# Decoder kernel: the down products of the grouped FFN in three pieces, each placed behind a group of transposes

## The chip, the cores and the metric

One core of a Trainium2 chip runs the whole kernel. The metric is the device time of one launch in microseconds (us); lower is better. TensorE is written PE, VectorE DVE, ScalarE ACT, GpSimd POOL, and SyncE's DMA queue SP.

## What is computed

A two-layer decoder over 64 sequences of 64 tokens with 256 channels (4096 rows). Each layer adds a mixer, a cross-attention and an FFN to the residual, each on a layer-normed input. The change lies in the last of these, the grouped FFN of the second layer; cut from the reference:

```python
scores = softmax(x @ gate_w.T)                       # 64 experts, top 8 kept
flat = w_e[:, inv_map]                               # 8 groups of 8
scalar = flat.sum(-1)                                # one weight per group
soft = softmax(where(flat == 0, NEG_INF, flat))
xg = x[:, None, :] + einsum('ngi,ghi->ngh', soft, mask_up_w)
g = einsum('ngh,gih->ngi', xg, gate_proj_w)          # 8 groups x 176
u = einsum('ngh,gih->ngi', xg, up_proj_w)
a = silu(g) * u
d = einsum('ngi,ghi->ngh', a, down_proj_w)           # 1408 -> 256
y = einsum('ng,ngh->nh', scalar, d)
```

## The kernel before

The 4096 rows are 32 tiles of 128; a block is two tiles (`TB = 2`, `NBLK = 16`), numbered n = 0 to 15. The program has stages: `s1`, `s2`, `s3` (first layer's mixer, cross-attention, router), `shared` and `experts` (its mixture of experts), then the second layer's `s4` (time mixing, RWKV style, with scans on DVE), `s5` (cross-attention) and `s6` (the grouped FFN). While `s6` works on block n, `s5` and `s4` work on blocks n+1 and n+2 or so. From about 1100 us on, these three stages are all there is.

Each stage has one generator per engine (`pe_s6`, `dve_s6`, `act_s6` and so on), cut into pieces by `yield`. The function `weave` merges the pieces of all stages into one instruction stream per engine. It orders them by a table of numbers (`START` for a block's start, `TURNS` for the n-th piece of a block on an engine), so the order is written out by hand. Each engine then executes its stream strictly in order, and waits on semaphores where an input or a buffer is not ready.

The tile i of a block in `s6`, on PE: for each of the 8 groups g, a short product with 32 rows (line 2027) and two products with 128 rows (L2035) make the gate and up halves `u{i}{g}` in a PSUM bank. ACT takes the Silu (L2161), DVE multiplies it by the up half and by the group's weight and writes the activation `AG` (L2131, step `ag{i}{g}`). PE transposes `AG` in eleven 128-column chunks, in three groups `at{i}0`, `at{i}1`, `at{i}2` of 4, 4 and 3 (L2046), ACT copies each group from PSUM to `AT` (L2168), and eleven products `AT` by `WD` (L2056) accumulate in the bank `d{i}`. DVE adds it to the residual `X` (L2136, step `x{i}`), and the tile is stored.

In the order table the first tile's three groups of transposes and its products stand around a piece of `s5`: the back-transposes of attention for a tile, L1772, whose result DVE divides (L1824, L1826) and POOL adds to `X` (L1887); DVE's layer-norm statistics (L451 to L458, L849), POOL's power (L920) and ACT's normalisation (L913) follow, and PE's transposes L1978 open the next block of `s6`. The second tile's groups stand around a piece of `s4` (L1528, the key, value and receptance products) and around L2005, the product of the next block's group weights. DVE and ACT turn L2005's result into the block's soft weights (L2099 to L2106, Exp at L2153, L2109 to L2117), which PE transposes (L2013) and DVE copies (L2123) for the next block's L2027.

Eight PSUM banks are shared out in rings; `s6` has banks 4 to 7. `bank.take` hands out the next bank of the ring, `bank.empty` is the wait for the last reader of the bank, `bank.made` and `bank.full` are its filling. An f32 product or transpose is two instructions in the trace (x22 for eleven products); the streams listed below count it once.

Of the kernel before, what the change touches and what calls it, by code (L numbers as in the profile page):

```python
# [224 lines left out]
def build(nc, t, out):  # L225
    ctx = ExitStack()
    with ctx:
# [3 lines left out]
        def sem(name):  # L231
            return ctx.enter_context(nc.semaphore(name))

        def steps(name, lanes, names):
            return Steps([sem(f"{name}_{i}") for i in range(lanes)], names)
# [3 lines left out]
        for g, names in GROUPS.items():  # L239
            col = 0  # L240
            for n in names:
# [24 lines left out]
        bank = Banks([ctx.enter_context(nc.psum_tensor(f"ps{i}", [P, 512], F32)) for i in range(8)],  # L266
                     [sem(f"full{i}") for i in range(8)],
                     RINGS)
# [22 lines left out]
        WD = BIG[:, 0:2816].rearrange("p (k n) -> p k n", k=11)  # L291
# [33 lines left out]
        l_ffn, l_wd = Loads(sem("l_ffn"), 6), Loads(sem("l_wd"), 2)  # L325
# [9 lines left out]
        for i in range(2):  # L335
            L = Lane(AR[i], 0, small[i])
# [277 lines left out]
        for base in (AR[2], BIG):  # L614
            L, at = Prod(), Lane(base)
# [88 lines left out]
        for i, base in enumerate((AR[2], BIG)):  # L704
            L = Lane(base, 0, small[2 + i])
# [562 lines left out]
        for i in range(2):  # L1268
            L = Lane(AR[i])
# [676 lines left out]
        s6 = []  # L1946
        for i, base_ in enumerate(((AR[2], 0), (BIG, 5632))):
            L = Lane(*base_, small[2 + i])
# [14 lines left out]
        s6v = steps("s6v", 2, "stat aggr var nm mx sb sm rc pn t80 mr0 t81 mr1 we weT gs nz fl fm fs fsum frc so soT "  # L1963
                    + " ".join(" ".join(f"ag{i}{g}" for g in range(8)) + f" x{i}" for i in range(TB)))
        s6a = steps("s6a", 2, "h hT ex fe " + " ".join(" ".join(f"sg{i}{g}" for g in range(8))
                                                     + f" at{i}0 at{i}1 at{i}2" for i in range(TB)))
# [4 lines left out]
        def pe_s6(e, n):  # L1971
            L, k = s6[n % 2], lambda g: ("s6", n, g)
            ps = bank.take("s5", k("T"), s6a, n, "hT")
            e.wait_ge(*s6a.at(n, "h"))
            e.wait_ge(*bank.empty(k("T")))
            for c in range(2):
                for i in range(TB):
                    m = e.transpose(ps[:, c * 256 + i * P:c * 256 + i * P + P], L.h[:, i, c * P:c * P + P], ident)  # L1978
            m.then_inc(*bank.made(k("T")))
            yield  # L1980
            ps = bank.take("s5", k("r"), s6v, n, "sb")
            e.wait_ge(*s6a.at(n, "hT"))
            if n == 0:
                e.wait_ge(*l_ffn.at())
            e.wait_ge(*bank.empty(k("r")))
            for i in range(TB):
                for c in range(2):
                    m = e.matmul(ps[:, 64 * i:64 * i + 64], L.hT[:, c, i * P:i * P + P], GW[:, c, :], start=c == 0,
                                 stop=c == 1, skip_group_check=True)
            m.then_inc(*bank.made(k("r")))  # L1990
            yield
            ps = bank.take("s5", k("we"), s6v, n, "weT")
            e.wait_ge(*s6v.at(n, "we"))
            e.wait_ge(*bank.empty(k("we")))
            for i in range(TB):
                m = e.transpose(ps[0:64, i * P:i * P + P], L.we[:, i, :], ident)
            m.then_inc(*bank.made(k("we")))
            yield
            ps = bank.take("s5", k("f"), s6v, n, "fl")
            e.wait_ge(*s6v.at(n, "weT"))  # L2000
            if n == 0:
                e.wait_ge(*ffv.at(0, "mg7"))
            e.wait_ge(*bank.empty(k("f")))
            for i in range(TB):
                m = e.matmul(ps[:, 64 * i:64 * i + 64], L.soT[:, i * P:i * P + P], PM, start=True, stop=True,  # L2005
                             skip_group_check=True)
            m.then_inc(*bank.made(k("f")))
            yield
            ps = bank.take("s6", k("so"), s6v, n, "soT")
            e.wait_ge(*s6v.at(n, "so"))  # L2010
            e.wait_ge(*bank.empty(k("so")))
            for i in range(TB):
                m = e.transpose(ps[:, i * P:i * P + P], L.so[:, i, :], ident)  # L2013
            m.then_inc(*bank.made(k("so")))
            for i in range(TB):
                ts = slice(i * P, i * P + P)
                for b in range(2):
                    yield
                    if i == 0 and b == 0:
                        e.wait_ge(*s6v.at(n, "soT"))  # L2020
                    for q in range(4):
                        g = 4 * b + q
                        bank.take("s6", k(f"u{i}{g}"), s6v, n, f"ag{i}{g}")
                        e.wait_ge(*bank.empty(k(f"u{i}{g}")))
                    for q in range(4):
                        rows, ps = slice(32 * q, 32 * q + 32), bank.of(k(f"u{i}{4 * b + q}"))
                        e.matmul(ps[:, 0:352], L.soT[rows, ts], MG[rows, b, :], start=True, stop=False,  # L2027
                                 skip_group_check=True)
                    for q in range(4):
                        if q:  # L2030
                            yield
                        g = 4 * b + q
                        ps = bank.of(k(f"u{i}{g}"))
                        for c in range(2):
                            m = e.matmul(ps[:, 0:352], L.hT[:, c, ts], WG[:, c, g * 352:g * 352 + 352], start=False,  # L2035
                                         stop=c == 1, skip_group_check=True)
                        m.then_inc(*bank.made(k(f"u{i}{g}")))
                for c in range(3):
                    yield
                    w = min(4, 11 - 4 * c)  # L2040
                    ps = bank.take("s6", k(f"at{i}{c}"), s6a, n, f"at{i}{c}")
                    e.wait_ge(*s6v.at(n, f"ag{i}{(2, 5, 7)[c]}"))
                    e.wait_ge(*bank.empty(k(f"at{i}{c}")))
                    for q in range(w):
                        c0 = (4 * c + q) * P
                        m = e.transpose(ps[:, q * P:q * P + P], L.AG[:, c0:c0 + P], ident)  # L2046
                    m.then_inc(*bank.made(k(f"at{i}{c}")))
                yield
                ps = bank.take("s6", k(f"d{i}"), s6v, n, f"x{i}")
                if n == 0 and i == 0:  # L2050
                    e.wait_ge(*l_wd.at())
                e.wait_ge(*bank.empty(k(f"d{i}")))
                for q in range(11):
                    if q % 4 == 0:
                        e.wait_ge(*s6a.at(n, f"at{i}{q // 4}"))
                    m = e.matmul(ps[:, 0:256], L.AT[:, q, :], WD[:, q, :], start=q == 0, stop=q == 10, skip_group_check=True)  # L2056
                m.then_inc(*bank.made(k(f"d{i}")))

        def dve_s6(e, n):
            L, k, t0 = s6[n % 2], lambda g: ("s6", n, g), n * TB  # L2060
# [380 lines left out]
```

## Time and profile before

| | us |
|---|---|
| median of 3 runs | 1994.3 (1991.42 to 1996.79) |
| the profiled execution's own time | 1996.22 |
| its span, first to last instruction | 1994.4 |
| PE busy (15824 matmuls) | 1873.4, 94% of the span |
| DVE busy | 1379.2, 69% |
| ACT busy | 1002.6, 50% |
| POOL busy | 620.9, 31% |
| mean granted PE clock | 0.99 of full |

Busy shares are means over unlike stages. What ended the span is told by the chain of waits, which follows the last instruction back to what released it. Idle time of an engine is listed with the instruction before which it fell and the one that ended it.

### The profile page before, as it was taken

The numbers are of one execution on the slowest core, as the hardware profiler recorded it, in microseconds if no ns is written. First come the engines' busy times: TensorE is split into PE (matmuls) and PEld (weight loads), VectorE is DVE, ScalarE is ACT, GpSimd is POOL, SyncE is SP. The second block draws the span as 40 slices with busy tenths as digits, with TensorE's granted clock in tenths as the row PEclk, the third lists the DMA queues.
The fourth block names the chain that finished last, engine by engine and source line by source line (L and its number), as shares of the span: only waits on it lengthen the run. The fifth ranks groups of instructions, "written<-read, shape, count | busy, mean of one in ns | idle before, by whom it ended". The sixth has DMA issues, their size and how long they took to land.

```text
span 1994.4 us, 42066 instructions
## 1 busy us (share of the span) xinstructions
PE 1873.4 (94%) x15824; PEld 1494.6 (75%) x15824; DVE 1379.2 (69%) x3622; ACT 1002.6 (50%) x1984; POOL 620.9 (31%) x991
## 2 busy tenths in 40 slices
PE   6999999999999989999977999999999999999998
PEld 5788888888888779998865666666766666666666
DVE  3677888778878645444688777777667778777732
ACT  1455555545555544444544555554555555555552
POOL 0334343343434640100333333323233323323200
PEclk9999999999999999999998999999999999999999
DMA  6320000011421352323211000000000000000200
GB/s 169 99 84 15 15 28 15 25 30 34 160 69 51 130 201 96 117 92 132 89 54 62 22 22 22 15 9 22 23 22 22 22 5 18 23 28 27 72 6 8
DMA packets 79639, 107.60 MB, mean 54 GB/s; under 512 B 15441, under 2 KB 62545, under 8 KB 79057
## 3 DMA queue, kind: packets, MB, share of 16 engines
q1 hardware_dynamic: 73296, 88.12, 13.9%
q0 software_dynamic: 6144, 16.79, 2.5%
q8 instruction: 130, 2.13, 0.4%
q14 instruction: 69, 0.56, 0.1%
HBM read 63.99 MB, written 40.89 MB: 53 GB/s over the span
## 4 chain that ended last, share of the span: by engine, by line
PE 76%; DVE 11%; ACT 5%; issue 3%; POOL 2%; DMA 2%; SPq 1%; DVEq 0%; ACTq 0%; POOLq 0%
PE ps L2035 16%; PE ps L385 7%; PE ps L1406 6%; PE ps L766 6%; PE ps L823 5%; PE ps L1431 3%; PE ps L2027 3%; PE ps L444 2%; PE ps L1528 2%; PE ps L1738 2%; PE ps L1763 2%; PE ps L783 2%; PE ps L1538 1%; DVE arena L1573 1%; PE ps L796 1%
## 5 line engine op out<-in xcount | busy, mean ns | idle before, releaser
L2035 PE MATMUL ps<-EARLY,BIG 128*128 128x352 f32 x512 | 167.0, 473 | 0.0
L2035 PE MATMUL ps<-EARLY,arena 128*128 128x352 f32 x512 | 166.7, 472 | 0.0
L1406 PE MATMUL ps<-arena 128*128 128x128 f32 x1136 | 140.3, 279 | 10.6 <-DVE arena L1466 3.6
L1406 PEld LDWEIGHTS ps<-arena 128*128 128x128 f32 x1136 | 135.8, 194 | 16.6 <-issue 7.7
L385 PE MATMUL ps<-arena,EARLY 128*128 128x256 f32 x640 | 147.8, 382 | 0.2 <-DVE small L480 0.2
L1657 POOL DMA_INDIRECT arena<-results_by_slot,posi x64 | 63.3, 989 | 268.7 <-DVE X L1610 145.1
L2035 PEld LDWEIGHTS ps<-EARLY,BIG 128*128 128x128 f32 x512 | 94.7, 192 | 64.7 <-issue 22.0
L2035 PEld LDWEIGHTS ps<-EARLY,arena 128*128 128x128 f32 x512 | 94.3, 192 | 64.4 <-issue 21.8
L1486 ACT ACTIVATE arena<-ps,BIG 128x128 f32<-128x128 f32 x304 | 92.7, 367 | 87.8 <-PE ps L1406 86.0
L385 PEld LDWEIGHTS ps<-arena,EARLY 128*128 128x128 f32 x640 | 119.3, 191 | 15.5 <-DVE small L480 0.6
L1264 POOL DMA_INDIRECT rows_by_slot<-staged,posi x64 | 63.2, 987 | 132.0 <-DMA staged<-rows_by_token 107.3
L498 DVE SCALAR_TENSOR_TENSOR arena<-ps,c,arena 128x252 f32<-128x252 f32 (+2 forms) x192 | 91.3, 476 | 6.8
L1845 ACT ACTIVATE arena<-ps 128x512 f32<-128x512 f32 x128 | 66.1, 603 | 57.0 <-PE ps L1752 56.8
L1528 PE MATMUL ps<-arena,w_kvro 128*128 128x256 f32 x384 | 88.9, 390 | 4.2 <-DVE arena L1817 4.2
L2161 ACT ACTIVATE BIG<-ps 128x176 f32<-128x176 f32 x128 | 39.8, 317 | 100.6 <-PE ps L2035 99.6
L1669 POOL TENSOR_SCALAR arena<-arena,om 128x256 f32<-128x256 f32 x96 | 51.9, 554 | 118.4 <-ACT arena L1621 118.4
L2131 DVE SCALAR_TENSOR_TENSOR BIG<-BIG,ps 128x176 f32<-128x176 f32 x128 | 47.1, 389 | 58.1 <-ACT BIG L2161 58.1
L1528 PEld LDWEIGHTS ps<-arena,w_kvro 128*128 128x128 f32 x384 | 73.5, 195 | 16.9 <-issue 5.8
L1460 DVE TENSOR_TENSOR arena<-arena 128x256 f32<-128x256 f32 x76 | 31.6, 423 | 77.8 <-ACT arena L1486 76.8
L1817 DVE TENSOR_REDUCE arena<-ps 128x8 f32<-128x512 f32 x128 | 79.4, 683 | 5.3 <-PE ps L1738 5.2
L1431 PE MATMUL ps<-BIG,arena 128*128 x304 | 73.1, 384 | 9.3 <-DVE arena L1460 7.8
L2131 DVE SCALAR_TENSOR_TENSOR arena<-arena,ps 128x176 f32<-128x176 f32 x128 | 46.6, 389 | 50.4 <-ACT arena L2161 50.4
(413 smaller groups left out, 4679.0 us busy)
## 6 DMA issues: line engine op xcount, KB each, us to landing
arena<-rows_by_slot SPq DMA_DIRECT2D x38, 256.0 KB, 2.8
results_by_slot<-arena SPq DMA_DIRECT2D x38, 256.0 KB, 2.1
rows_by_slot<-zrow SPq DMA_DIRECT2D x3, 2304.0 KB, 16.0
X<-in_x SPq DMA_DIRECT2D x8, 512.0 KB, 6.6
rows_by_token<-BIG SPq DMA_DIRECT2D x16, 256.0 KB, 3.2
columns_by_block<-BIG SPq DMA_DIRECT2D x16, 256.0 KB, 3.4
staged<-rows_by_token SPq DMA_DIRECT2D x16, 256.0 KB, 3.0
arena<-columns_by_block SPq DMA_DIRECT2D x16, 256.0 KB, 3.0
```

Source lines behind the costliest of these rows:

```text
L385: m = e.matmul(ps[:, f * 256:f * 256 + 256], w_in[:, c, c0 + f * P:c0 + f * P + P], L.hT[:, c, :], start=c == 0, stop=c == 1, skip_group_c ...
L498: m = e.scalar_tensor_tensor(c3[:, :, d:64], s3[:, :, 0:64 - d], convw[:, f, 3 - d:4 - d], c3[:, :, d:64], ALU.mult, ALU.add)
L766: m = e.matmul(ps[:, f * 256:f * 256 + 256], Aw[:, c, (2 * g + f) * P:(2 * g + f) * P + P], L.hT[:, c, :], start=c == 0, stop=c == 1, skip ...
L823: m = e.matmul(ps[:, 0:256], L.qT[:, q, i * P:i * P + P], Bw[:, q, :], start=q == 0, stop=q == 7, skip_group_check=True)
L1406: m = e.matmul(ps[:, f * P:f * P + P], L.W[q][:, w:w + P], src[:, q, c * P:c * P + P], start=c == 0, stop=c == 1, skip_group_check=True)
L1431: m = e.matmul(ps[:, 0:256], L.z[:, q, c * P:c * P + P], BIG[:, bass.ds(pe_reg[ex.A.j0 + 2 * n + q] + (3584 + c * 1792), 256)], start=c == ...
L1486: m = e.activation(dst[:, q, c * P:c * P + P], bank.of(k(f"{name}{q}"))[:, c * P:c * P + P], func, bias=BIG[:, bass.ds(act_reg[ex.A.j0 + 2 ...
L1528: m = e.matmul(ps[:, f * 256:f * 256 + 256], kvro[:, j, c, f * P:f * P + P], L.mx[j][:, c, :, :], start=c == 0, stop=c == 1, skip_group_ch ...
L1817: e.tensor_reduce(L.hq[:, i, :, 2 * q:2 * q + 2, 8], bank.of(k(f"s{i}{q}"))[:, :].rearrange("p (g k l) -> p g k l", g=4, k=2), AX, ALU.max ...
L1845: e.activation(L.PT[:, q, :, :, :], bank.of(k(f"w{i}{q}"))[:, :].rearrange("p (b g n) -> p b g n", b=2, g=4), ACT.Exp, scale=8.0 ** -0.5). ...
L2035: m = e.matmul(ps[:, 0:352], L.hT[:, c, ts], WG[:, c, g * 352:g * 352 + 352], start=False, stop=c == 1, skip_group_check=True)
L2131: e.scalar_tensor_tensor(L.AG[:, g * 176:g * 176 + 176], L.sg[:, g % 4, :], L.s8[0][:, 8 * i + g:8 * i + g + 1], bank.of(k(f"u{i}{g}"))[:, ...
```

## The change

The eleven down products of a tile are cut into pieces of 4, 4 and 3. The first four now stand in the piece of the second group of transposes, behind them; the next four in the piece of the third group, behind them; the last three alone in the piece that held all eleven. Each piece waits for ACT's copy of its own group. The PSUM bank `d{i}` is taken behind the first group of transposes, where before it was taken last, so in the ring it now comes second of the four: the second group's transposes go to the bank after it, which one later group of the gate and up products has used. The tables `START` and `TURNS` and the number of pieces are the same.

```diff
+                def down(first, last):
+                    e.wait_ge(*s6a.at(n, f"at{i}{first // 4}"))
+                    for q in range(first, last):
+                        m = e.matmul(bank.of(k(f"d{i}"))[:, 0:256], L.AT[:, q, :], WD[:, q, :], start=q == 0, stop=q == 10,
+                                     skip_group_check=True)
+                    return m
+
                 for c in range(3):
                     yield
...
                     m.then_inc(*bank.made(k(f"at{i}{c}")))
-                yield
-                ps = bank.take("s6", k(f"d{i}"), s6v, n, f"x{i}")
-                if n == 0 and i == 0:
-                    e.wait_ge(*l_wd.at())
-                e.wait_ge(*bank.empty(k(f"d{i}")))
-                for q in range(11):
-                    if q % 4 == 0:
-                        e.wait_ge(*s6a.at(n, f"at{i}{q // 4}"))
-                    m = e.matmul(ps[:, 0:256], L.AT[:, q, :], WD[:, q, :], start=q == 0, stop=q == 10, skip_group_check=True)
-                m.then_inc(*bank.made(k(f"d{i}")))
+                    if c == 0:
+                        bank.take("s6", k(f"d{i}"), s6v, n, f"x{i}")
+                        if n == 0 and i == 0:
+                            e.wait_ge(*l_wd.at())
+                        e.wait_ge(*bank.empty(k(f"d{i}")))
+                    else:
+                        down(4 * c - 4, 4 * c)
+                yield
+                down(8, 11).then_inc(*bank.made(k(f"d{i}")))
```

What it moves in PE's stream at a block's first tile (the difference of the two streams; before, L2046 is the transposes and L2056 the products; in the changed file these are L2053 and L2041, and all other lines named keep their numbers up to L2035):

```order
 L1763 MATMUL ps<-arena 32x256 x8
-L2046 MATMUL ps<-c,BIG 128x128 x8
-L1772 MATMUL ps<-c,arena 128x128 x4
-L2046 MATMUL ps<-c,BIG 128x128 x3
-L2056 MATMUL ps<-BIG 128x256 x11
+L2053 MATMUL ps<-c,BIG 128x128 x8
+L2041 MATMUL ps<-BIG 128x256 x4
+L1772 MATMUL ps<-c,arena 128x128 x4
+L2053 MATMUL ps<-c,BIG 128x128 x3
+L2041 MATMUL ps<-BIG 128x256 x7
 L1978 MATMUL ps<-c,arena 128x128 x4
```

Four products now stand ahead of `s5`'s transposes L1772, and seven instead of eleven behind the third group.

In PE's stream at a block's second tile:

```order
-L2046 MATMUL ps<-c,arena 128x128 x4
+L2053 MATMUL ps<-c,arena 128x128 x4
 L1528 MATMUL ps<-arena,w_kvro 128x256 x12
 L2005 MATMUL ps<-EARLY,BIG 128x64 x2
-L2046 MATMUL ps<-c,arena 128x128 x7
-L2056 MATMUL ps<-BIG,arena 128x256 x11
+L2053 MATMUL ps<-c,arena 128x128 x4
+L2041 MATMUL ps<-BIG,arena 128x256 x4
+L2053 MATMUL ps<-c,arena 128x128 x3
+L2041 MATMUL ps<-BIG,arena 128x256 x7
 L2013 MATMUL ps<-c,BIG 128x128 x2
```

Four products now stand between the second and the third group of transposes; nothing of another stage is passed.

ACT's stream there, before (the changed kernel has the same rows in the same order, with L2174 for L2168 and L2159 for L2153):

```order
L1630 ACTIVATE arena<-arena 128x8x64
L1632 ACTIVATE arena<-ps 128x512
L2168 ACTIVATE arena<-ps 128x512
L2168 ACTIVATE arena<-ps 128x384
L1635 ACTIVATE arena<-arena 128x8x64
L1638 ACTIVATE arena<-arena 128x512
L1640 ACTIVATE arena<-arena 128x512
L2153 ACTIVATE BIG<-BIG 128x128
```

The copies of the second and third group (L2168) stand ahead of four activations of other work, the last of which is the Exp L2153.

## Rows read from the trace of the kernel before

**Rows 1.** The page's part 4, chain that ended last: share of the span by engine
```profile
PE 76%; DVE 11%; ACT 5%; issue 3%; POOL 2%; DMA 2%; SPq 1%; DVEq 0%; ACTq 0%; POOLq 0%
```
**Rows 2.** Waits of PE, 1120 to 1994 us: us in total, times, longest us
```profile
PE ps L2027 <- DVE X L2136: 22.5, 15, 1.6
PE ps L1978 <- ACT arena L913: 3.7, 7, 0.6
PE ps L1978 <- ACT BIG L913: 3.7, 7, 0.5
PE ps L2013 <- DVE BIG L2117: 3.5, 7, 0.6
PE ps L2013 <- DVE arena L2117: 2.8, 6, 0.5
```
**Rows 3.** Groups of instructions: op, count | busy us, mean ns | PE idle before, us
```profile
L2056 PE MATMUL ps<-BIG,arena 128*128 128x256 f32 x352 | 78.6, 380 | 0.0
```
**Rows 4.** Timeline of PE, a first tile: start us, us, line, count [idle before]
```profile
1529.12 1.09 PE L2046 MATMUL ps<-c,BIG 128*128 128x128 f32 x8
1530.05 0.60 PE L1772 MATMUL ps<-c,arena 128*128 128x128 f32 x4
1530.48 0.49 PE L2046 MATMUL ps<-c,BIG 128*128 128x128 f32 x3
1530.81 4.91 PE L2056 MATMUL ps<-BIG 128*128 128x256 f32 x22
1536.25 0.66 PE L1978 MATMUL ps<-c,arena 128*128 128x128 f32 x4 [0.52 <-ACT arena L913]
```
**Rows 5.** Timeline of ACT at the same place
```profile
1529.26 0.60 ACT L1850 ACTIVATE arena<-ps 128x512 f32<-128x512 f32 x1 [1.15 <-PE ps L1763]
1529.81 1.69 ACT L2168 ACTIVATE BIG<-ps 128x512 f32<-128x512 f32 x3
```
**Rows 6.** Chain of waits behind L1772: start us, us, what
```profile
1530.69 0.37 DVE small L1824
...
1532.56 0.77 DVE small L451 x2
...
1535.11 1.10 ACT arena L913 x2
```
**Rows 7.** Timeline of PE, a second tile
```profile
1502.54 0.93 PE L2046 MATMUL ps<-c,arena 128*128 128x128 f32 x7
1503.31 4.92 PE L2056 MATMUL ps<-BIG,arena 128*128 128x256 f32 x22
1508.72 0.44 PE L2013 MATMUL ps<-c,BIG 128*128 128x128 f32 x2 [0.49 <-DVE BIG L2117]
1509.08 1.15 PE L1752 MATMUL ps<-arena 32*128 32x256 f32 x16
1511.85 0.87 PE L2027 MATMUL ps<-BIG 32*128 32x352 f32 x8 [1.62 <-DVE X L2136]
```
**Rows 8.** Chain of waits at the same place
```profile
1503.85 0.87 ACT arena L2168 x2
1504.72 0.52 ACT arena L1635
...
1506.34 0.21 ACT BIG L2153
...
1507.18 1.48 DVE BIG L2117 x4
```
**Rows 9.** Timeline of PE: L2027 in three other blocks
```profile
1391.84 1.56 PE L2027 MATMUL ps<-BIG 32*128 32x352 f32 x8 [1.62 <-DVE X L2136]
...
1452.54 1.27 PE L2027 MATMUL ps<-BIG,arena 32*128 32x352 f32 x8 [1.62 <-DVE X L2136]
...
1627.18 1.56 PE L2027 MATMUL ps<-BIG 32*128 32x352 f32 x8 [1.65 <-DVE X L2136]
```
**Rows 10.** A stretch: us, PE, PEld, DVE, ACT, POOL busy (count), PEclk, DMA share, GB/s
```profile
1392.00:1396.00 4.00, 4.00 (x13) 1.92 (x14) 3.93 (x5) 0.30 (x1) 1.65 (x1) 0.50 0.00 0
```
**Rows 11.** Timeline of DVE where the second set of gathers starts
```profile
1768.02 2.05 DVE L1554 SCALAR_TENSOR_TENSOR X<-arena,pAB,X 128x256 f32<-128x256 f32 x4 [1.20 <-DMA arena<-results_by_slot,posi]
```
**Rows 12.** Who ended PE's idle time before L2046: us, times
```profile
  DVE BIG L2131: 0.4, 2
```

## The prediction

> **What bounds the kernel.** I read the chain of waits first. PE has 76% of it and DVE 11% [rows 1], so time is lost where PE's in-order stream is made longer or waits. Next I asked what PE waits for where the grouped FFN runs, from 1120 us on [rows 2]: always the same three places of a block. L1978 waits for ACT's L913 14 times, L2013 for DVE's L2117 13 times, L2027 for DVE's L2136 15 times. In front of the down products, PE idles 0.0 us in total [rows 3]; in front of the transposes, DVE's activations cost 0.4 us in two places [rows 12]. So ACT's copies are never late for the products: the change has no wait here to fill. The question left is what its new order delays.
>
> The blocks repeat: L2027 comes at 1511.85 [rows 7] and two blocks on at 1627.18 [rows 9], 57.66 us each. I walk through one.
>
> **First tile, PE.** Eight transposes start at 1529.12, L1772 at 1530.05, the third group at 1530.48, the products at 1530.81, and L1978 at 1536.25 after 0.52 us of waiting [rows 4]. The chain of waits runs from L1772 through DVE (1530.69), the statistics (1532.56) and ACT's L913 (1535.11 to 1536.21) into L1978 [rows 6]. Its pieces stand within hundredths of one another: it has no slack. The products lie beside this chain and cost nothing.
>
> Now four products stand ahead of L1772. Their cost: the run of 22 instructions takes 4.91 us, the last one 0.38 [rows 3, 4], so one starts every (4.91 - 0.38) / 21 = 0.216 us and eight take 1.7 us. They also wait for ACT's first copy. ACT is in L1850 until 1529.86 and begins the three copies at 1529.81, 1.69 us for all [rows 5]; the first is done about a third in, at 1530.4. PE would be ready with the transposes at 1530.0 and stands still until 1530.45: 0.5 us with the weight load. L1772 comes 1.7 + 0.5 = 2.2 us late, the whole chain with it, and L1978 starts near 1538.45. PE has the same work, so it ends it only the 0.5 us of standing still later and idles some 2.3 us in place of 0.52. Nothing makes it up: L1978 heads the next block's router and PE's stream is in order. Cost: **2.2 us**; low end 1.7 (no standing still), high end 2.7 (the copy as late again). I take the middle, since rows 5 give it directly.
>
> There are 15 such places: 14 with a wait at L1978 [rows 2] and one near 1927 us with the same chain. One is different: at 1768.02 DVE waited 1.20 us for the gathers [rows 11]. A DVE that comes 2.2 us later pays 1.0 of it there; PE's own L1978 to L1988 then bind a little, and I take 1.3. Sum: 14 x 2.2 + 1.3 = **32.1 us**.
>
> **Second tile, PE and ACT.** The first group lies far ahead, so the copy that the first four products need is there, and PE has no new wait. But the third group's transposes now follow four products. Before, the seven transposes started at 1502.54 [rows 7], and ACT ran both copies from 1503.85 without a gap into L1635 at 1504.72, L1640, and Exp L2153 at 1506.34, whose result makes L2117 at 1507.18 and then L2013 at 1508.72 [rows 7, 8]. ACT is dense there and on the chain. After: the second group ends its issue at 1503.0 (0.93 us for seven with the last one's 0.27: 0.11 each), four products take it to 1504.7, three transposes finish at 1505.2, and the third copy starts at 1505.25. Before it started half-way through the two, near 1504.25. ACT's L1635, L1638, L1640 and L2153 stand behind it in the stream and all come 1.0 us later; so do L2117, L2013, and then L2027, since L2136 follows on DVE. The products themselves end where they did: the last three need the third copy at 1506.9 and it is there at 1505.75. Cost: **1.0 us**, from 0.5 (POOL or DVE bound in between by something I don't see) to 1.5. It falls 13 times, where L2013 waits [rows 2]: **13.0 us**.
>
> The three other second tiles and the last first tile stand in the thinner end of the program, with nothing of the time mixing beside them. The same steps give each something between 0 and 1.0; I take 1.3 us for all of them together (an estimate).
>
> **The other edits** go together. The bank taken second instead of last makes the second group's transposes wait for one later activation of DVE; before, such waits were 0.4 us in all [rows 12], and at 1529 and 1502 the activations are long done: nothing. The weights' and the bank's waits move ahead and are met. The number of instructions of every kind stays, no DMA is added or moved, and no queue is passed but ACT's, counted above. `X` is written by L2136 in the same place of DVE's stream.
>
> **The clock.** In three blocks L2027 took 1.27 to 1.56 us where 0.87 is usual [rows 7, 9], and in one of them the granted clock was 0.50, that is 1.2 for 2.4 GHz [rows 10]. It fell behind L2013 and L1752, the sparsest stretch of the block: PE idles 0.49 and 1.62 us around little work [rows 7]. The next L2027 came 60.70 and 59.31 us later than the one before in two such cases against 57.66 [rows 7, 9]: 1.6 to 3.0 us each, 2 in the mean. The change makes this stretch 1.0 us longer, from 3.6 to 4.6 us. I take three more such falls, 6 us, from 0 to 20.
>
> At the first tile a gap of 2.3 us appears, longer than any of these two. Nearly full work stands on both sides, and with 0.5 us there the clock never fell. From these rows I count none there. The Trainium skill, "TensorE: Matmul & The Clock Gate", Part 4 (PE-mode transpose), says that transposes don't count as PE work for the gate. What follows the gap, L1978 and L1724, is transposes. By that rule the stretch without counted work would be near 3.7 us and the clock would fall there too; that is a rival below. No trace so far has such a gap ahead of transposes, so none shows it either way.
>
> **Sum:** 32.1 + 13.0 + 1.3 + 6 = 52.4 us. The profiled execution took 1996.22 us, so the like of it would take 2048.6; on the median of 1994.3 it is **2046.7 us**, 2.6% slower.
>
> **Rivals.**
> 1. *The clock falls behind the new gap too.* For it: a gap of 2.3 us where 0.49 and 1.62 around some work were enough three times in 13. Against it: dense products until the gap. Price: 14 x 1.6 = 22 us more, 2069. Chance 0.15. (This is what the skill's rule on transposes gives.)
> 2. *Only the first tile counts.* ACT's delay at the second tile may be taken up, if L1588 on DVE, which follows L2117, waits for something else. Against it: the chain goes through ACT. Price: 1994.3 + 32.1 + 1.3 + 3 of clock = 2031. Chance 0.15.
> 3. *No change that can be measured* (0.3%, 6 us, is what a measurement of this kernel tells from none). The chain behind L1772 would have to have 2 us of slack; rows 6 show none. Chance 0.04.
> 4. *Faster.* The pieces fill PE's waits for copies. It needs products that wait inside the run, unseen as idle time; 0.5 us in each of 32 runs would give 16 us, 1978. It decides from the point where a copy ends after its products could start. At 1503.31 the products start with their first copy long there, and 0.216 us per instruction is the same within the run. Chance 0.03. That the change does nothing to the order is excluded by the listed streams.
>
> Forecast 0.63. **Range:** from 2024 (rival 2 at the low end of the first tile's cost, 1.7) to 2074 (rival 1 with some falls longer); outside it, rivals 3 and 4 and the ends. Faster 0.03, same 0.04, slower 0.93.
>
> **What would show it.** In the changed profile: PE idle before the first four products at the first tile, 0.4 to 0.5 us, on ACT's copy; L1772 3.1 us after the first of the eight transposes, where it was 0.93 [rows 4]; the wait at L1978 2.2 to 2.4 us; ACT idle about 1 us before the third copy at the second tile; the wait at L2013 near 1.5 us; 60.9 us per block without a clock fall. Wrong would be: an idle time at L1978 near 0.5, blocks of 57.7 us, or a half clock in most blocks at L1724.

## The result and the profile after

| | before | after |
|---|---|---|
| median, us | 1995.55 (4 runs, 1991.42 to 1998.7) | 2074.27 (4 runs, 2066.04 to 2082.75) |
| ratio | | 1.0379, interval 1.0349 to 1.0409 |
| the profiled execution's own time | 1996.22 | 2077.95 |
| its span | 1994.4 | 2076.1 |
| mean granted PE clock | 0.99 | 0.965 |

The change makes the kernel 3.8% slower. On the 1994.3 us of the prediction the ratio gives 2069.9 us, near the upper end of its range; the median itself, 2074.27, stands at that end. The direction was right; the next tables show that the size was made of other parts. Where a single execution is read below, it is the profiled one, which for the changed kernel is 3.7 us above its median.

The page's part 4, chain that ended last, for the changed kernel (compare [rows 1]):

```profile
PE 81%; DVE 8%; ACT 5%; issue 3%; POOL 1%; DMA 1%; SPq 0%; DVEq 0%; ACTq 0%; POOLq 0%
```

PE's share rose from 76% to 81%. It has the same 15824 instructions but is busy with them for 1925.7 us, where it was 1873.4.

The waits of PE in the changed kernel, 1120 to 2076 us (us in total, times, longest; compare [rows 2]):

```profile
PE ps L2027 <- DVE X L2142: 19.0, 13, 1.5
PE ps L1978 <- ACT BIG L913: 17.7, 8, 2.3
PE ps L1978 <- ACT arena L913: 15.8, 7, 2.3
PE ps L2013 <- DVE BIG L2123: 8.1, 8, 1.1
PE ps L2013 <- DVE arena L2123: 6.9, 7, 1.1
...
PE ps L2041 <- ACT BIG L2174: 2.2, 9, 0.3
...
PE ps L2041 <- ACT arena L2174: 2.0, 8, 0.3
```

L1978 waits 33.5 us in 15 places, where it was 7.4. L2013 waits 15.0 where it was 6.3. A wait that was not there before [rows 3] stands ahead of the products, 0.25 us each time. L2027 waits a little less, 1.46 for 1.62 us.

The first tile of a block, PE's timeline (start us, us, line, count, idle before; compare [rows 4]). In these rows an f32 product is two instructions (x8 for four) and a transpose is one (x8 for eight), unlike what the section on the kernel before says of transposes:

```profile
1562.80 1.09 PE L2053 MATMUL ps<-c,BIG 128*128 128x128 f32 x8
1564.14 2.00 PE L2041 MATMUL ps<-BIG 128*128 128x256 f32 x8 [0.25 <-ACT BIG L2174]
1565.97 0.60 PE L1772 MATMUL ps<-c,arena 128*128 128x128 f32 x4
1566.41 0.49 PE L2053 MATMUL ps<-c,BIG 128*128 128x128 f32 x3
1566.73 3.19 PE L2041 MATMUL ps<-BIG 128*128 128x256 f32 x14
1572.18 0.70 PE L1978 MATMUL ps<-c,arena 128*128 128x128 f32 x4 [2.26 <-ACT arena L913]
1572.67 1.91 PE L1724 MATMUL ps<-c,arena 128*128 128x128 f32 x8
```

From the eight transposes to L1772 it is 1565.97 - 1562.80 = 3.17 us, where it was 0.93: 2.24 us later. The wait at L1978 is 2.26 us. L1724 takes 1.91 us; without a fall of the clock (a stretch in which the granted clock is 0.50, that is 1.2 for 2.4 GHz) it takes 1.04.

The second tile, the chain of waits of the changed kernel (start us, us, what; compare [rows 8]):

```profile
1665.23 0.49 ACT arena L2174
1665.72 0.52 ACT arena L1635
1666.24 0.52 ACT arena L1638
1666.76 0.52 ACT arena L1640
1667.28 0.21 ACT BIG L2159
...
1668.11 1.17 DVE BIG L2123 x4
```

and PE's timeline there, the second group of transposes (compare [rows 7]):

```profile
1662.53 0.61 PE L2053 MATMUL ps<-c,arena 128*128 128x128 f32 x4
```

From the transposes to L1635 it is 1665.72 - 1662.53 = 3.19 us, where it was 1504.72 - 1502.54 = 2.18: 1.0 us later, as foreseen, and the Exp follows without a gap. But DVE's L2123 takes 1.17 us, where it was 1.48.

**What a block costs.** The distance from one L2005 to the next is the length of a block (worked out from the starts of L2005 in the trace). The regular blocks are those of the L2005 of n = 1 to 12, where all three stages are at work. Before, a regular block was 57.64 to 57.66 us without a fall of the clock (58.77 in the one that waits for the gathers [rows 11]); in the changed kernel it is 60.38 in the one regular block that has none, and 64.83 to 64.86 in ten blocks in a row. The clock fell at two places, here in two windows of the changed kernel (length; PE, PEld, DVE, ACT, POOL busy; granted clock; DMA share; GB/s; compare [rows 10]):

```profile
1637.50:1640.90 3.40, 3.40 (x18) 3.34 (x16) 1.34 (x7) 2.55 (x4) 0.89 (x2) 0.50 0.00 0
1671.70:1678.50 6.80, 6.19 (x28) 3.21 (x32) 6.73 (x7) 1.83 (x4) 1.65 (x1) 0.50 0.01 2
```

The first begins 0.5 us into L1978, behind the new gap (call it the first place), the second 9.5 us behind L2005, around L1752 and L2027 (the second place, where the falls of before lie). Beyond the first block, the trace of before has 3 such stretches, all at the second place, and that of after 23: 11 at the first and 12 at the second. (In the first block every kernel here has one more, 3 to 5 us behind its L2005; it is not counted.)

**Where the 81.7 us between the two profiled executions are.** All 15 blocks and the tail behind the last L2005 came 84.8 us later; the part up to the first L2005 was 3.0 us shorter, which is within what it varies between runs. Falls: the ten blocks cost 64.85 - 60.38 = 4.47 us each by them, one other 1.5 and one 4.5, 50.7 in all, less the 6.2 of before (3.04, 1.64 and 1.53 in three blocks): **44.5 us**. The order of the instructions: the rest, **40.3 us**.

### The profile page after: what moved, and what is told of

It is laid out like the page before. It is cut to its first block, busy times and chain, and to the rows that moved or that the text cites. A ratio compares the mean times of both kernels' runs of the same rounds, so it can differ in the third digit from the quotient of the medians.

```text
span 2076.1 us, 42035 instructions
## 1 busy us (share of the span) xinstructions
PE 1925.7 (93%) x15824; PEld 1524.3 (73%) x15824; DVE 1374.6 (66%) x3622; ACT 1005.8 (48%) x1984; POOL 621.1 (30%) x991
## 4 chain that ended last, share of the span: by engine, by line
PE 81%; DVE 8%; ACT 5%; issue 3%; POOL 1%; DMA 1%; SPq 0%; DVEq 0%; ACTq 0%; POOLq 0%
PE ps L2035 16%; PE ps L385 7%; PE ps L1406 6%; PE ps L766 5%; PE ps L823 5%; PE ps L1528 4%; PE ps L2041 3%; PE ps L1431 3%; PE ps L2027 3%; PE ps L444 2%; PE ps L1763 2%; PE ps L1724 2%; PE ps L1738 2%; PE ps L783 1%; PE ps L1538 1%
## 5 line engine op out<-in xcount | busy, mean ns | idle before, releaser
L2035 PE MATMUL ps<-EARLY,arena 128*128 128x352 f32 x512 | 172.6, 485 | 0.0
L2035 PE MATMUL ps<-EARLY,BIG 128*128 128x352 f32 x512 | 172.5, 485 | 0.0
L2035 PEld LDWEIGHTS ps<-EARLY,arena 128*128 128x128 f32 x512 | 96.7, 197 | 68.8 <-issue 27.0
L2035 PEld LDWEIGHTS ps<-EARLY,BIG 128*128 128x128 f32 x512 | 96.5, 196 | 68.2 <-issue 26.2
L2041 PE MATMUL ps<-BIG 128*128 128x256 f32 x352 | 82.2, 382 | 2.2 <-ACT BIG L2174 2.2
L2041 PE MATMUL ps<-BIG,arena 128*128 128x256 f32 x352 | 82.2, 382 | 2.3 <-ACT arena L2174 2.3
```

Source lines behind the costliest of these rows:

```text
L2041: m = e.matmul(bank.of(k(f"d{i}"))[:, 0:256], L.AT[:, q, :], WD[:, q, :], start=q == 0, stop=q == 10, skip_group_check=True)
```

## The experiments

All twelve kernels compute the reference's outputs in full. In the short diffs `down` and `bank` are those of the change. "No-fall block" is the distance of two L2005 in the regular blocks in which the clock did not fall; falls are those of the one profiled execution of each kernel, beyond the first block. How much their number varies from one execution to the next isn't known; the times of the changed kernel spread over 17 us, with a mean granted clock of 0.964 to 0.971.

| kernel | median us (runs) | ratio to before, interval | no-fall block | falls: first place, second place |
|---|---|---|---|---|
| before | 1995.55 (4) | | 57.65 | 0, 3 |
| after | 2074.27 (4) | 1.0379 (1.0349 to 1.0409) | 60.38 | 11, 12 |
| e1_second_tile_only | 2004.76 (10) | 1.0032 (1.0014 to 1.005) | 58.13 | 0, 2 |
| e2_first_tile_only | 2048.71 (4) | 1.0243 (1.0195 to 1.0292) | 59.74 | 4, 8 |
| e3_bank_only | 1994.38 (10) | 0.9984 (0.9965 to 1.0004) | 57.50 | 0, 3 |
| e4_fill_both | 2034.31 (4) | 1.0174 (1.0138 to 1.021) | 60.38 | 0, 0 |
| e5_fill_first | 2048.72 (2) | 1.0249 (1.02 to 1.0298) | 60.37 | 0, 5 |
| e6_fill_second | 2045.06 (2) | 1.0228 (1.0197 to 1.026) | 60.38 | 8, 0 |
| e7_behind_1772 | 2007.27 (8) | 1.0045 (1.0023 to 1.0067) | 58.31 | 0, 2 |
| e8_copy_late_after | 2045.06 (2) | 1.0231 (1.0178 to 1.0283) | 59.73 | 6, 6 |
| e10_first_plus_work | 2051.09 (4) | 1.0247 (1.021 to 1.0283) | 60.15 | 6, 5 |
| b3_bank_late_fill | 1993.37 (10) | 0.9971 (0.9951 to 0.9991) | 57.50 | 0, 0 |
| b5_bank_fill | 1990.37 (12) | 0.9964 (0.9943 to 0.9985) | 57.50 | 0, 0 |
| b6_bank_fill_one | 1986.85 (6) | 0.9933 (0.9907 to 0.9958) | 57.50 | 0, 0 |

The kernel before, run beside them on the same chip, had medians of 1996.84 (e1 to e4), 1997.68 (e5, e7, e8, b3) and 1999.32 us (e6, e10, b5, b6). In e2 one of the four runs took 4845 us; the ratio leaves it out, and the median of the other three is 2045.56.

### The parts of the change, one at a time: e1, e2, e3

In e1 the pieces stand in the second tile only, in e2 in the first only; the other tile has all eleven products in a row behind the third group. In e3 no tile has pieces, and what is left of the change is the bank's new place in the ring.

```diff
-                    else:
+                    elif i == 1:
                         down(4 * c - 4, 4 * c)
                 yield
+                if i != 1:
+                    down(0, 4)
+                    down(4, 8)
                 down(8, 11).then_inc(*bank.made(k(f"d{i}")))
```

(e2 has 0 in both places, e3 a number that no tile has.)

> The pieces are kept at the second tile of a block alone; the first tile has all eleven products in a row behind the third group, as before. Order-and-clock theory: the order costs 0.48 us in 13 blocks, about 7 us, the wait at L1978 is back at 0.5 us, and half-clock stretches come behind L2013 in about half of the blocks, 5 to 25 us: 2005 to 2027 us. Order-only theory (the clock is a by-product that costs little): 2002. First-tile theory (all of it comes from the four products ahead of L1772): 1996.

> The pieces are kept at the first tile alone. Order-and-clock theory: the order costs 2.24 us in 14 blocks, 30 us, and a half-clock stretch of 3.4 us behind L1978 in nearly every block costs 1.55 us each, 20 us more: 2040 to 2050. Order-only theory: 2026. If the falls at L1978 come only where those at L2013 have come before (the two make each other), few falls are seen here and the time is 2028 to 2034.

> The order of the instructions is that of the kernel before; only the PSUM bank of the down products is taken second of the four, with its wait behind the first group of transposes. Order-and-clock theory: 1995 us, within 0.3% of before, blocks of 57.66 us. Bank theory (the later release of the banks delays the transposes or the next block): 2005 or more, with PE waits on L2131 before the transposes.

The no-fall blocks add up: e3 is 57.50, e1 57.50 + 0.63, e2 57.50 + 2.24, and the changed kernel 57.50 + 0.63 + 2.24 = 60.37 (60.38 measured). The bank alone is worth -0.15 us per block. The waits of PE in e3 show it in one row, the same as in the changed kernel:

```profile
PE ps L2027 <- DVE X L2145: 19.0, 13, 1.5
```

L2027 waits 1.46 us, not 1.62; L2145 is L2136 there. DVE isn't earlier: in the traces L2027 starts 0.26 us behind the end of that instruction before and 0.10 us behind it in e3 and in the changed kernel. This wasn't foreseen, and why the place in the ring does it stays open.

e2 is slower than its order alone accounts for: 12 falls. Eight of them lie in blocks that follow one another, 61.4 us apart, and none of the eight is behind the new gap. PE's timeline of e2:

```profile
1531.11 0.44 PE L2013 MATMUL ps<-c,BIG 128*128 128x128 f32 x2 [0.47 <-DVE BIG L2126]
1531.48 1.15 PE L1752 MATMUL ps<-arena 32*128 32x256 f32 x16
1534.09 1.32 PE L2027 MATMUL ps<-BIG 32*128 32x352 f32 x8 [1.47 <-DVE X L2145]
1535.34 2.65 PE L2035 MATMUL ps<-EARLY,BIG 128*128 128x352 f32 x4
```

and one window of it:

```profile
1534.40:1537.80 3.40, 3.40 (x12) 1.40 (x5) 3.33 (x5) 0.30 (x1) 1.64 (x1) 0.50 0.02 5
```

The waits of 0.47 and 1.47 us at the second place are those of e3, where the clock fell there in 3 of 13 blocks. So e2 has the same gap at the second place as e3, and the clock falls there nearly three times as often. And e1, whose waits there are longer (1.1 and 1.46), has only 2 falls, where the order-and-clock theory had expected them in about half of the blocks. The length of the gap doesn't decide it alone; what stands elsewhere in the block counts as well. e2 differs from e3 in two things there, the gap of 2.26 us and a block longer by 2.24.

### Both costs of the clock taken away: e4, e5, e6

e4 is the changed kernel with products that PE makes for nothing (identity by a piece of `WD`, into the bank that is taken next anyway), so that it isn't idle: five before the wait of L1978, two before that of L2013, three before that of L2027, in blocks n > 0. e5 has only the five, e6 only the two and the three.

```diff
             ps = bank.take("s5", k("T"), s6a, n, "hT")
-            e.wait_ge(*s6a.at(n, "h"))
             e.wait_ge(*bank.empty(k("T")))
+            if n > 0:
+                for q in range(5):
+                    e.matmul(ps[:, 0:256], ident, WD[:, q, :], start=True, stop=True, skip_group_check=True)
+            e.wait_ge(*s6a.at(n, "h"))
```

> The changed kernel, and in PE's gaps before L1978 (five), L2013 (two) and L2027 (three) products of the identity with the down weights into the bank that PE fills next; their results are overwritten. They keep PE at work and wait for nothing new. Order-and-clock theory: no half-clock stretch in the grouped FFN's blocks, blocks of 60.4 us, 2027 us (2022 to 2034): the 46 us of clock are gone and the 37 us of order remain. Order-only theory: 2070 or more, since work is added. Clock-only theory (the order alone is harmless): 1996.

> The changed kernel with filling products in the gap before L1978 alone. If the two falls of a block are independent: those behind L1978 (1.55 us each) vanish and those behind L2013 (2.9 us each) stay in every block, blocks of 63.3 us, 2060 us. If the falls come in every block only because the lengthened block repeats them at the same place: with the first gone the others become rare, blocks mostly of 60.38 us, 2030 to 2045 us.

> The changed kernel with filling products before L2013 and L2027 alone; the gap before L1978 stays. If the falls behind L1978 stand on their own, as with the first tile alone, they come in most blocks: blocks of 60.4 us grow by 0.8 to 1.6 us, 2044 to 2056 us. If both places need each other, the block is 60.38 us and the time 2034.

PE's timeline of e4 at the first tile (L1977 are the products for nothing, L1981 is L1978):

```profile
1550.38 3.19 PE L2053 MATMUL ps<-BIG 128*128 128x256 f32 x14
1553.41 2.32 PE L1977 MATMUL ps<-BIG,c 128*128 128x256 f32 x10
1555.82 0.66 PE L1981 MATMUL ps<-c,arena 128*128 128x128 f32 x4
1556.31 1.04 PE L1724 MATMUL ps<-c,arena 128*128 128x128 f32 x8
```

The gap is full, L1981 starts when ACT has its input, and L1724 is back at 1.04 us. All twelve regular blocks of e4 take 60.37 to 60.40 us, and the clock falls nowhere in them. With nothing removed and work added the time drops from 1.0379 to 1.0174, by about 40 us: that is what all falls of the changed kernel cost.

Before has falls too, of 6.2 us in its profiled execution. So by the times of whole runs the order is 34.7 (from 1.0174) plus 6.2, 41 us, close to the 40.3 read from the trace. The clock's part of the change is the rest of the 76 us, about 35; the profiled execution, slower than the median, shows 44.5. The fills aren't quite free: in the last block but one, where the program is thin, e4 takes 50.64 us and the changed kernel 48.65.

Filling either place does more than half of it. e5 and e6 (two runs each) stand at 1.0249 and 1.0228, by their medians 14 and 11 us above e4, where the changed kernel stands 40 above. In e5 the second place is untouched, with its waits of 1.1 and 1.46 us, and the falls there went from 12 to 5, four of them of 6.8 us. In e6 the first is untouched, with 2.26 us, and those there went from 11 to 8, six of 3.4 us and two of 6.8.

In the traces, a block's excess over the 60.38 us gives the falls' cost: about 17 us at the first place and 34 at the second in the changed kernel, 13 at the second in e5, 16 at the first in e6. So the influence runs one way: filling the first place took away most of the second's falls, while filling the second left the cost of the first nearly as it was. e6 gains as much as e5 because the second place was the larger part.

e5 also answers the open point of e2. It has e1's waits at the second place and no gap of 2.26 us either; what differs is the first tile, whose pieces and fills make its block 60.38 us for 58.13. It has 5 falls at the second place for e1's 2. The changed kernel has the gap as well, and 12. So both the longer block and the gap seem to count, in one execution each; that it is the length as such, and not what fills it, isn't shown.

### What sets the size of the two order costs: e7, e8

e7 undoes only the step past L1772: at the first tile L1772 stands ahead of all products again, eight products stand between it and the third group of transposes, and the last three behind that.

```diff
                     yield
+                    if i == 0 and c == 2:
+                        down(0, 4)
+                        down(4, 8)
...
-                    else:
+                    elif i:
                         down(4 * c - 4, 4 * c)
```

> At the first tile the first eight products stand behind L1772 and ahead of the third group of transposes, the last three behind that; the second tile is as in the changed kernel. Theory that the 2.24 us come from what stands ahead of L1772: the wait at L1978 is 0.5 to 0.7 us again and the block is 58.13 us as with the second tile alone, up to 0.2 more because the last three products now wait for the third copy: 2003 to 2012 us. Theory that any product between the groups of transposes costs the same: 60.4 us per block and more, 2030 or above.

PE's timeline of e7:

```profile
1533.87 0.60 PE L1772 MATMUL ps<-c,arena 128*128 128x128 f32 x4
1534.31 3.70 PE L2041 MATMUL ps<-BIG 128*128 128x256 f32 x16
1537.85 0.49 PE L2056 MATMUL ps<-c,BIG 128*128 128x128 f32 x3
1538.92 1.56 PE L2041 MATMUL ps<-BIG 128*128 128x256 f32 x6 [0.58 <-ACT BIG L2177]
1540.32 0.60 PE L1978 MATMUL ps<-c,arena 128*128 128x128 f32 x4
```

The wait of 2.26 us at L1978 is gone; in its place the last three products wait 0.58 us for their copy. The block is 58.31 us, 0.18 more than e1's. The 2.24 us of the first tile were the products ahead of L1772, and cutting the run elsewhere still brings nothing.

e8 is the changed kernel with one number of ACT's table moved (70.7 to 98.5), so that the third copy of the second tile stands behind the Exp instead of ahead of L1635.

> The changed kernel, and one number of the order table: ACT's copy of the second tile's third group stands behind the Exp (L2153 of before) in place of ahead of L1635. Theory that the second tile's cost is ACT's place in its stream: the 0.63 us go, and 0.39 us more, the copy's own share of the chain before: L2123 comes earlier, blocks of 59.4 us without a fall. Falls behind L1978 stay (1.55 us each): 2036 to 2046 us. If ACT's stream is not the cause: as the changed kernel, 64.85 us per block, 2074.

The 0.63 us go: a no-fall block is 59.73, that of e2. More doesn't go. With the copy out of its way, ACT runs into POOL:

```profile
1591.62 0.63 ACT L1640 ACTIVATE arena<-arena 128x512 f32<-128x512 f32 x1 [0.33 <-POOL arena L1677]
```

POOL's L1677 starts only when DVE's L1583 releases it. So the Exp, and with it DVE's small products, come no earlier behind L2005 than before (5.03 us in both).

What sets the 0.63 itself is on POOL and DVE. POOL's timeline before:

```profile
1507.01 1.30 POOL L1684 TENSOR_TENSOR arena<-arena 128x512 f32<-128x512 f32 x1
```

in the changed kernel:

```profile
1667.65 1.28 POOL L1684 TENSOR_TENSOR arena<-arena 128x512 f32<-128x512 f32 x1
```

and in e8, with DVE's:

```profile
1592.92 1.27 POOL L1684 TENSOR_TENSOR arena<-arena 128x512 f32<-128x512 f32 x1
...
1593.09 1.45 DVE L2123 TENSOR_TENSOR arena<-arena 128x32 f32<-128x32 f32 x4
```

DVE's four small products begin at 1507.18 before [rows 8], at 1668.11 after (the chain of waits above) and at 1593.09 in e8. In all three DVE's four small products end 0.35 us behind POOL's L1684 (1508.66 and 1508.31; 1669.28 and 1668.93; 1594.54 and 1594.19), whenever they began. All 14 traces show it, in each of their first 14 blocks (0.35 to 0.36 us): the first of the four takes 0.83 to 1.23 us, until L1684 is over, the other three 0.18 each. The last two blocks have no L1684 beside them, and the four together take 0.49 to 0.50, as here in the kernel before:

```profile
1907.34 0.50 DVE L2117 TENSOR_TENSOR arena<-arena 128x32 f32<-128x32 f32 x4
```

So POOL's instruction sets their end. From L2005 to L1684 it is 4.86 us before (1502.15 to 1507.01) and 5.51 after (1662.14 to 1667.65), 0.65 more. POOL follows ACT's L1635, which came 1.03 us later, but before, L1677 had kept it busy until 0.4 us after L1635's end. That is the 0.63 to within hundredths.

The other number changed as well: e8 shows 6 falls at each place and stands at 1.0231, against 1.0379. With the block 0.65 us shorter and the gap of 2.26 us unchanged, the regular double fall of the changed kernel didn't come about. Like e2 with its eight, e8 has a row of six falls at the second place 61.4 us apart, with waits there of only 0.1 to 0.3 us and 1.46. Several expectations (e6, e8, e10) put the falls of such a row behind L1978; they lie at the second place.

### Is it the repetition? e10

e10 is e2 with one more product for nothing per block (0.43 us), ahead of another step (L1996), far from both gaps. If the falls come again and again because a block with one fall in it has just the length that repeats it, then another block length should break the row.

```diff
+            if n > 0:
+                e.matmul(ps[:, 0:256], ident, WD[:, 0, :], start=True, stop=True, skip_group_check=True)
             e.wait_ge(*s6v.at(n, "we"))
```

> The kernel with pieces at the first tile alone, and one more product of 0.43 us per block on PE's path, ahead of L1996. If the clock falls in every block because a block with one fall is just as long as what repeats it at the same place, a block 0.43 us longer breaks the pattern: falls behind L1978 in about half of the blocks, blocks of 60.2 and 61.8 us mixed, 2040 to 2048 us, no slower than without the added 6 us of work. If a gap of 2.3 us makes a fall by itself: every block 61.8 us, 2054 us.

It broke it in part: no row of eight, but pairs (at the second place 1357.5 and 1419.0, then 1664.7 and 1726.2, at the first 1200.5 and 1261.9, then 1507.7 and 1569.1) and one block with a fall of 6.8 us at each place. It has 11 falls instead of 12, in 10 of 13 blocks, and 1.0247 against 1.0243. That lies between what was expected of either theory. Work elsewhere in the block changed where the falls came; their number wasn't much lower for it. One execution of each kernel shows this, and the four times of e10 spread from 2041.66 to 2058.89. What exactly brings a fall in one block and not in the next stays open.

### Versions of the kernel before: b3, b5, b6

All three have the order of before, the bank taken second as in e3, and products for nothing in the waits of the second place. b5 has one before L2013 and three before L2027, b6 only the three; b3 is b5 with ACT's copy late as in e8.

```diff
+                    for q in range(4):
+                        bank.take("s6", k(f"u{i}{4 * b + q}"), s6v, n, f"ag{i}{4 * b + q}")
...
+                        if n > 0:
+                            e.wait_ge(*bank.empty(k("u01")))
+                            for q in range(3):
+                                e.matmul(bank.of(k("u01"))[:, 0:256], ident, WD[:, q, :], start=True, stop=True,
+                                         skip_group_check=True)
                         e.wait_ge(*s6v.at(n, "soT"))
```

> All eleven products in a row as before; the bank taken second; ACT's third copy of the second tile behind the Exp; one filling product before L2013 and three before L2027. Each piece of the theory gives its own share against before: bank 0.15 us and copy 0.39 us per block, 13 times, 7 us, and no clock falls, 6 us: 1983 us (1978 to 1988). If the copy's place is not on the chain: 1988. If the fills cost time: 1990 or more.

> All eleven products in a row and ACT's order as before; the bank taken second; one filling product before L2013 and three before L2027. Blocks of 57.50 us with no clock fall: 1989 to 1992 us against 1997. If the late copy of the last experiment had been worth its 0.39 us, this one is 5 us slower than that, 1998.

> As the last one, without the product before L2013: three before L2027 alone. If the gap of 1.5 us before L2027 is what lets the clock fall, the same 1989 to 1992 us; if both gaps count, a fall in one or two of 13 blocks, 1991 to 1995 us.

PE's timeline of b6 (L2025 the products for nothing, L2033 is L2027):

```profile
1502.29 0.44 PE L2013 MATMUL ps<-c,BIG 128*128 128x128 f32 x2 [0.48 <-DVE BIG L2132]
1502.65 1.15 PE L1752 MATMUL ps<-arena 32*128 32x256 f32 x16
1503.73 1.56 PE L2025 MATMUL ps<-BIG,c 128*128 128x256 f32 x6
1505.27 0.87 PE L2033 MATMUL ps<-BIG 32*128 32x352 f32 x8
```

The 1.46 us are full, L2033 is at 0.87 us, and no block of the three kernels beyond the first shows a fall. All three are a little faster than before, by intervals that leave out 1: b6 by 0.4% to 0.9%. From the blocks and the tail of its profiled execution 7 us are accounted for (893.6 against 900.5 us), of which the bank is 2.0 and before's falls 6.2, less some that the fills cost: the last block but one takes 45.46 us, where it takes 43.86 in e3; the rest of its 12.5 us is within the spread of the part ahead of them (the first L2005 came between 1091 and 1107 us in the runs profiled), and the intervals of b3, b5 and b6 overlap. b3 was expected at 1983 us, 1978 to 1988, and came at 1993.37, no faster than b5: the late copy brings nothing here. As in e8, ACT's L1640 then waits 0.33 us for POOL's L1677, and DVE's products begin and end where they did.

## Why the prediction was right, and where not

**The order.** The prediction's three terms of order make 46.4 us; measured were 40.3. Step by step:

- First tile, "2.2 us": 2.24, in e2 alone and in the trace (3.17 us where 3.1 was written; the wait at L1978 2.26 where 2.2 to 2.4 was). The first product starts 1564.14 - 1562.80 = 1.34 us behind the transposes, 0.41 later than L1772 did, where 0.5 was taken (PE's idle time there is 0.25 us, where 0.4 to 0.5 was expected), and the four products take 1.83, where 1.7 was. The two small errors nearly cancel. e7 shows that passing L1772 is the cause.
- "I take 1.3" where DVE had waited for the gathers: the block of 58.77 us before takes 60.37 to 60.38 without falls (e4), 1.61 more, of which 0.63 - 0.15 belongs to the others. 1.1 us for the first tile.
- Second tile, "1.0 us": ACT came late by this, but 0.63 reached L2013, whose wait is 1.1 us where 1.5 was expected. The low end's reason, POOL or DVE bound in between, held: it was POOL's L1684 beside L2123. The sign stood in [rows 8], where the four small products of L2117 took 1.48 us. 13 x 0.63 = 8.2 us instead of 13.0.
- The bank, "nothing": -0.15 us in 13 blocks, a gain of 2.0.
- The first tiles (14 x 2.24 + 1.1 = 32.5), the second (8.2) and the bank (-2.0) make 38.7 of the 40.3; 1.6 us is left for the thin end, where 1.3 was estimated.

**The clock.** This is the step that failed: "I take three more such falls, 6 us, from 0 to 20" and, for the new gap, "From these rows I count none there". Measured in the profiled execution were 20 more falls and 44.5 us; by the times of whole runs it is about 35. The prediction's own sign of being wrong, a half clock in most blocks at L1724, came: 11 of 13. Two things were missed.

First, the gap of 2.26 us does bring falls (11 in the changed kernel, 8 in e6 where it is the only place, none where it is filled). The rows showed no such gap and I let the dense products around it count against a fall. That was rival 1, and its price, 22 us, was of the right kind: 11 falls of about 1.5 us there make 17. The Trainium skill, "TensorE: Matmul & The Clock Gate", Part 4 (PE-mode transpose), by whose rule the clock would fall there, came out right for the changed kernel. That the transposes behind the gap are the reason isn't shown: no run has a gap of this length ahead of anything else, and e2, with the same gap, has no fall there in eight blocks in a row.

Second, falls at the old place, a term that I counted in threes, became the larger part: 11 of 6.8 us and one of 3.4, about 34 us together. I took its growth from the 1.0 us by which this stretch would be longer. e1, which has that longer stretch and nothing else, shows 2 falls, not more than before; e2, which has the old stretch, the new gap and a longer block, has 8 in a row; e5, which has the longer stretch and a longer block, has 5. What a change does elsewhere in the block counts at this place. What exactly makes the clock fall in one block and not in the next stays open.

So, against the profiled execution, the forecast was 6 us too high in the order and 38.5 too low in the clock. That the time still lies in the range is in part luck: its upper end stood for rival 1, falls at the new gap, while two thirds of the falls' cost came at the old place, by a way that no rival had.

**The rivals.** "Only the first tile counts" fell: e1 is 1.0032 (1.0014 to 1.005) with 0.63 us per block. "No change" fell: the chain of [rows 6] has no slack, and L1978 came late by all that L1772 did. "Faster, the pieces fill PE's waits for copies" fell too: e7 makes the pieces without passing L1772, and a wait of 0.58 us appears that hadn't been there.

## What to carry to other kernels

Before a run of instructions is cut up to fill waits, look whether the trace has a wait ahead of it: here it was 0.0 us. The first tile's piece only stood in the way of a transpose on which a chain through DVE, POOL and ACT hung, and the second tile's made ACT's copy late. When a change opens a gap of one or two us on PE, price the clock for the whole block and not for the gap: in a program of equal blocks, falls can come in every block at a place where they were rare before. Three products for nothing in a wait that can't be removed cost the regular blocks no time (57.50 us in b6 as in e3) and left no fall in them (b6, 0.7% faster than before, of which about half is accounted for).

## What the runs showed of the hardware

- **The same gap, another count of falls.** With waits of about 0.5 and 1.46 us at the second place, the clock fell in 3 of 13 blocks of 57.5 us (e3) and in eight blocks in a row of 61.38 us (e2). With 1.1 and 1.46 us it fell in 2 of 13 blocks (e1, no-fall block 58.13 us), 5 (e5, 60.37) and 12 (after, 60.38 with the gap of 2.26 us as well). A fall of 3.4 us cost 1.5 to 1.65 us of the block, one of 6.8 us some 3.0. The Trainium skill, "TensorE: Matmul & The Clock Gate", Part 1 (The HAM clock gate), calls the watch over PE's activity free-running, not tied to the kernel's start. The traces agree as far as this: position in the block and waits alone don't tell the outcome.
- **Filling one place can empty another.** With the gap behind which 11 falls came filled, the other place's falls went from 12 to 5, and their cost from 34 to 13 us (e5). Not the other way round: with that other place filled, the first kept 8 falls and 16 of 17 us (e6).
- **DVE's small products end with POOL's large one.** Four f32 products of 128x32 on DVE took 1.14 to 1.53 us beside POOL's product of 128x512 and ended 0.35 to 0.36 us behind it in all 196 blocks where the two met; in the 28 without it they took 0.49 to 0.50. Where they began 0.94 us later behind L2005 (after), they ended 0.65 later, as POOL's product did.
- **A bank taken earlier in the ring** took 0.15 us off each block (e3): L2027 starts 0.10 us behind the instruction of DVE that ends its wait, where it was 0.26. What makes the difference wasn't tried.
